# A Mamba layer with a quantised FFN: the products of zeros in the FFN taken out

### Which function is being tuned?

```python
x = _layernorm(x + _L0_attn_ref(x, W_in, conv_w, conv_b, W_x, A_log, D_param, dt_bias, W_out))   # Mamba, 256 channels, 16 states
x = _layernorm(x + _L0_ffn_ref(x, w_gate, w_up, w_down))

def _L0_ffn_ref(x, w_gate, w_up, w_down):      # 128 -> 352 -> 128
    gate = fp4_linear(x, w_gate)
    y = fp4_linear(x, w_up)
    h = jax.nn.silu(gate) * y
    return fp4_linear(h, w_down)
# fp4_linear rounds both operands to a grid of 8 magnitudes, scaled by the maximum of each block of 16
```

### What does the change do?

Two tuples of counts become zeros. `WARM_X[0]` products of 512 columns stood between the output projection and the first turn of x; `WARM_H[g]` products of 384 columns stood after the wait for the hidden tile g, ahead of all turns of the inner layer. 24 products of zeros fall away; all waits, all other instructions and their order stay. The products at the kernel's start (`WARM_UP`, `WARM_FIR`) stay too.

```diff
 WARM_UP = 12
 WARM_FIR = 14
-WARM_X = (16, 0, 0, 0)
-WARM_H = (4, 2, 2, 0)
+WARM_X = (0, 0, 0, 0)
+WARM_H = (0, 0, 0, 0)
```

### What does the profiler show before the change?

The page is one execution under the profiler, slowest core; times in us unless marked ns, Lnnn a source line. Parts: engine busy times, 40 slices in busy tenths (PEclk is TensorE's granted clock), DMA queues, the critical chain, the costliest instruction groups (busy, mean ns, idle before and its releaser), DMA issues.

```text
span 203.0 us, 1733 instructions; the slowest of 8 cores (200.0 to 203.0 us)
## 1 busy us (share of the span) xinstructions
PE 142.3 (70%) x393; PEld 57.3 (28%) x395; DVE 178.8 (88%) x312; ACT 127.3 (63%) x184; POOL 161.8 (80%) x131
## 2 busy tenths in 40 slices
PE   7959988893324498771244655789697599898872
PEld 2523332320000133220000421234243142644571
DVE  0497989969998989999998999999999999698953
ACT  2156697989996648899789314476566365045331
POOL 1484489997999999959999945999999899282363
PEclk9999999699555569998555559769979999999969
DMA  5940000000000000000000000000000000000001
GB/s 127 314 139 0 0 0 2 5 0 0 0 0 2 0 0 0 2 0 0 0 0 0 0 0 0 0 3 0 2 0 0 0 0 0 0 2 5 2 0 52
DMA packets 2555, 3.32 MB, mean 16 GB/s; under 512 B 240, under 2 KB 1776, under 8 KB 2544
## 3 DMA queue, kind: packets, MB, share of 16 engines
q1 hardware_dynamic: 2256, 2.94, 4.6%
q10 hardware_dynamic: 288, 0.27, 0.6%
HBM read 2.95 MB, written 0.26 MB: 16 GB/s over the span
## 4 chain that ended last, share of the span: by engine, by line
issue 25%; POOL 22%; DVE 20%; PE 17%; ACT 10%; DMA 3%; POOLq 0%; ACTq 0%; DVEq 0%
POOL weight L1266 13%; ACT weight L784 4%; POOL weight L1261 4%; DVE lag L1076 4%; PE kd_banks L461 4%; PE kd_banks L438 3%; DMA packed<-in_pack 3%; POOL dt L1274 3%; DVE weight L1044 3%; DVE xc L1146 2%; DVE kd_banks L1060 2%; PE kd_banks L498 2%; PE row_banks L522 2%; POOL pool_drive L1284 1%; DVE kd_banks L1030 1%
## 5 line engine op out<-in xcount | busy, mean ns | idle before, releaser
L784 ACT ACTIVATE weight<-lag,a_neg 128x512 f32<-128x512 f32 (+1 forms) x64 | 54.6, 925 | 8.6 <-DVE weight L1044 6.8
L1266 POOL TENSOR_TENSOR weight<-weight,u 128x1024 f32<-128x1024 f32 x22 | 51.0, 2353 | 2.4 <-ACT weight L784 2.4
L1044 DVE SCALAR_TENSOR_TENSOR weight<-weight,row_banks 128x512 f32<-128x512 f32 (+1 forms) x54 | 46.2, 901 | 1.8 <-POOL weight L1266 1.2
L522 PE MATMUL row_banks<-bc_parts,pick_row 96*128 96x512 bf16 x48 | 20.7, 506 | 30.9 <-DVE weight L1044 30.6
L1274 POOL TENSOR_TENSOR dt<-lag,xc 128x512 f32<-128x512 f32 x31 | 38.2, 1280 | 0.0
L612 PE MATMUL kd_banks<-dt,packed 128*128 128x512 f32 x64 | 34.4, 661 | 0.4
L1076 DVE TENSOR_TENSOR_SCAN lag<-weight,h,kd_banks 128x512 f32<-128x512 f32 x24 | 29.4, 1264 | 0.0
L1261 POOL TENSOR_TENSOR weight<-weight,u 128x1024 f32<-128x1024 f32 x9 | 21.0, 2349 | 2.1 <-ACT weight L784 2.1
L597 PE MATMUL row_banks<-bc_parts,pick_row 96*128 96x512 bf16 x32 | 12.1, 444 | 12.1 <-ACT xc L850 6.0
L522 PEld LDWEIGHTS row_banks<-bc_parts,pick_row 96*128 96x128 bf16 x48 | 3.7, 106 | 52.0 <-DVE weight L1044 42.7
L612 PEld LDWEIGHTS kd_banks<-dt,packed 128*128 128x128 f32 x64 | 12.9, 209 | 14.1 <-POOL dt L1274 6.5
(11 more groups left out here) (149 smaller groups left out, 265.2 us busy)
## 6 DMA issues: line engine op xcount, KB each, us to landing
gate<-in_w_ffn SPq DMA_DIRECT2D x1, 560.0 KB, 7.9
taps_bc<-in_taps SPq DMA_DIRECT2D x2, 256.0 KB, 6.8
pre_t<-in_x_pre SPq DMA_DIRECT2D x1, 512.0 KB, 7.2
pre_t<-in_x_pre SPq DMA_DIRECT2D x1, 257.5 KB, 4.2
seg_t<-in_x_seg SPq DMA_DIRECT2D x1, 257.5 KB, 7.1
x_res<-in_x_rows SPq DMA_DIRECT2D x1, 256.0 KB, 7.3
out<-out_rows SPq DMA_DIRECT2D x4, 64.0 KB, 1.5
packed<-in_pack ACTq DMA_DIRECT2D x1, 137.5 KB, 6.7
```

Source lines behind the costliest of these rows:

```text
L522: last = mm(piece_of(row_bank(c, s), piece), pick_row[:, s:s + 1].broadcast_to([ROWS, P]), bc_parts[:, tokens(c, piece)], start=True, stop ...
L784: fn(weight_at(c, s, half), lag[:, half, tokens(c)], ACT.Exp, scale=a_neg[:, half, s:s + 1]).then_inc(w_ready, 1)
L1044: V.scalar_tensor_tensor(w, w, 1.0, by, ALU.mult, ALU.mult, accum_out=acc[:, c, half, s:s + 1]).then_inc(acc_done, 1)
L1266: G.tensor_tensor(w, w, u[:, half, tokens(c)], ALU.mult).then_inc(z_weighted, 1)
```

### How long did it take before?

| | before |
|---|---|
| median of 3 runs (lowest, highest) | 206.94 us (206.21, 207.22) |
| the profiled execution, its time | 204.82 us |
| its span on the slowest core (core 6) | 203.0 us |
| spans of the cores | 200.0 to 203.0 us |
| mean granted TensorE clock of the cores | 0.832 to 0.872 |
| busy in the span: PE, DVE, ACT, POOL | 142.3, 178.8, 127.3, 161.8 us |

### What happened to the run time?

New time over old: 1.0133, so slower.

| | before | after |
|---|---|---|
| median in the first measurement | 206.78 us (4 runs) | 209.60 us (4 runs) |
| ratio to before, 95% interval | | 1.0133 (1.0099 to 1.0167) |
| measured a second time, beside the experiments | 206.86 us (9 runs) | 209.56 us (4 runs), ratio 1.0129 (1.0103 to 1.0155) |
| profiled execution, its time | 204.82 us | 209.28 us |
| its span, slowest core | 203.0 us (core 6) | 207.5 us (core 5) |

One of the four runs of after (212.6 us) had one die disturbed and is left out of the ratio. The change makes the kernel 1.3% slower, about 2.7 us. The two profiled spans differ by more, 4.5 us, because the profiled execution of before was a short one: its first quantised tile of x ended at 180.93 us, that of after at 182.51 us, with no instruction changed ahead of it.

A forecast was written before the change was run, and what follows sets the result against it. Bound taken: TensorE waits for GpSimd's first quantised tile, then turn, copy, gate and up run in series before VectorE's first hid, and VectorE is nearly always busy after. 206.94 + 1.4 - 0.15 = 208.2 us, range 206.6 to 209.8 us.

The forecast's parts named there:

- The products of zeros are off the path, and the first turn gains at most 0.2 us.: Between output projection and first turn: zeros fill TensorE's wait for the first quantised tile; turn starts at most 0.2 us earlier.
- The clock will fall near 180 us, on nearly every core.: Before the first turn: TensorE idle from about 177.6 to 180.9 us, so granted clock falls from 1.00 to 0.50.
- Gate and up at half the clock make the first hid 1.4 us late, less 0.15 us from the earlier turn.: First gate to first up product: 1.46 us, 2.9 us at half clock; earlier turn gives back 0.1 to 0.2 us.
- The sum ends with this shift, as VectorE is busy from there on.: From the first hid to about 194 us VectorE is nearly always busy, so a late first hid shifts the rest.
- The tail counts as zero, since a fall is there already.: Tail: fall already there; the shift and missing 8 products may move it either way by under 1 us, counted as zero.

### Why was the prediction right, and where it was short?

The main cause of the loss is that TensorE's granted clock falls from 1.00 to 0.50 around the first turn of x, now that TensorE is idle for 3.24 us ahead of it. The chain turn, copy, gate and up, which VectorE waits for, then runs at half the clock, twice over. With the 16 products ahead of the turn alone taken out the kernel took 208.81 us against 206.83 us (ratio 1.0086, 1.0021 to 1.0151; measured again, 1.0090, 1.0061 to 1.0119), with the 8 of the inner layer alone taken out 206.84 us. A second part of the loss, in the tail, comes from the 8 products, but only once the 16 are gone. "First tile" below is the end of the first quantised tile of x, "hid" VectorE's product of gate and up for a tile; a low stretch is a time with the granted clock at 0.50, and the tail is the down products and the closing norm. Times are of the slowest cores, 6 before and 5 after.

- *The products of zeros are off the path, and the first turn gains at most 0.2 us.* Right: the turn began 0.14 us after the first tile instead of 0.19 us, a gain of 0.05 us. With 8 of the 16 kept it began 0.05 us after it, and the first hid came 0.07 us sooner, at 2.23 instead of 2.30 us.
- *The clock will fall near 180 us, on nearly every core.* Right: on seven of eight cores it fell 0.2 to 0.5 us ahead of the first tile, at 179.9 to 182.1 us; on the eighth 1.5 us after it. With 8 products kept, and 1.43 us of idle time instead of 3.24 us, it fell there on none. By the Trainium skill, in "TensorE: Matmul & The Clock Gate", section "What's actually happening", the clock has two levels, 1.2 and 2.4 GHz, and TensorE's recent activity decides which is granted. The traces agree: the granted clock read 0.50 or 1.00, and products that nobody reads kept it at 1.00.
- *Gate and up at half the clock make the first hid 1.4 us late, less 0.15 us from the earlier turn.* The mechanism was right, and the first hid was 1.40 us late (3.70 instead of 2.30 us after the first tile), but the terms were not quite these. From the first gate to the first hid it took 2.75 us instead of 1.49 us, 1.26 us more (gate 1.54 instead of 0.86 us, up 1.38 instead of 0.76 us). The turn and the copy behind it, which the prediction left out, added 0.19 us, and the earlier turn gave back 0.05 us instead of 0.15 us. That the total met the 1.4 us is in part luck.
- *The sum ends with this shift, as VectorE is busy from there on.* This term was too small. The prediction expected such a fall as the tail's, which lasted 3.4 us; this one lasted 6.8 us. So the second pair of gate and up was slow too, VectorE waited again (0.70 us), and the second hid came 2.17 us late (6.90 instead of 4.73 us). That is 0.77 us more.
- *The tail counts as zero, since a fall is there already.* This was the other undersized term, within the "under 1 us" that the prediction allowed for it. The tail's low stretch also grew, from 3.4 to 6.8 us: before, TensorE's last twelve products ran after the clock had come back at 197.4 us (the prediction read about 197.6 us) and took 1.50 us; now most of them ran ahead of its return at 202.6 us, and they took 2.07 us. From the fourth hid to the statistics of the third tile in the closing norm it was 10.03 us instead of 9.36 us, 0.67 us more.

1.40 + 0.77 + 0.67 = 2.8 us; the medians differ by 2.8 us (209.60 less 206.78 us), and the ratio of the second measurement (1.0129) gives 2.7 us. The forecast had 1.25 us, and its range, 206.6 to 209.8 us, held the result only near its end.

The 8 products of the inner layer act only together with the others. With the 16 in place, leaving the 8 out changed nothing (ratio 1.0001, 0.9977 to 1.0025). With the 16 gone, the 8 kept the clock up in the tail: without them the FFN ended 24.9 to 25.2 us after the first tile on 15 of 16 cores, with them 23.4 to 23.6 us on all 16, 15 of which had no low stretch in the tail. That is about 1.5 us of FFN; the medians of the two kernels, run on the same chip, differ by 0.9 us (209.56 and 208.67 us).

Not shown: why the low stretches last twice as long here. One difference is seen in the rows and was not tested: before, TensorE worked through nearly all of the low stretch of the tail (busy 3.35 of 3.4 us), while after it kept waiting within both long ones (busy 5.6 and 6.1 of 6.8 us). Nor was the whole change tried with the start of an execution held fixed, so why single cores fall 1.5 us later stays open. One thing goes with it in the traces: the two cores that fell late, one with all 24 products out and one with the 16 out, both had a low stretch of 3.4 us that began 19 us ahead of the first tile, and none of the other 30 cores of these two kernels had one there. Such a core lost less: with the whole change it ended 22.4 us after the first tile, not 24.9 us or more.

### What carries over to other kernels?

Instructions off the critical path, whose results nobody reads, can still set the speed of those on it: look at the granted clock of the stretch behind them before taking them out. In a serial chain at the hand-over from other engines to TensorE a fall costs its full price: 1.4 us for the first turn, gate and up here. Half the filler was enough for that stretch: 8 products in place of 16 kept the clock at 1.00 up to the first hid on all eight cores, and the kernel took 207.07 us against 206.83 us. So such a count is to be tested in steps and not only on or off.

### What did the runs show of the hardware?

- A fall outlasted the return of the work: after the whole change TensorE had its first work 0.5 us behind the fall, and the clock came back 6.8 us behind it (182.1 and 189.0 us on core 5). In seven traces of eight cores the low stretches of the FFN lasted either 3.4 us or 6.8 us, leaving aside those that the end of the span cuts off.
- With the early fall and no products of zeros behind it, a second low stretch began about 13.7 us after the first had, on 15 of 16 cores; with 8 such products behind it, on one of 16.
- Matmuls of a tile of zeros kept the granted clock at 1.00: with 16 or 8 of them ahead of the first turn it did not fall there on any of 24 cores, without them it fell on all 32, on 30 ahead of the first quantised tile and on two 1.4 to 1.5 us after it.
- The cores of one execution stand 2 to 5 us apart ahead of the FFN, with the same instructions (first tile of x at 178.70 to 180.93 us in the kernel before, at 179.02 to 184.13 us with the 8 products of the inner layer taken out). Changes in the last stage can be read only from a mark within it.
